# A fused Mamba and attention kernel: PSUM ring of four single banks in place of two double banks

### What is the reference?

```python
def _temporal_experts(xt, idx, qw, qb, kw, kb, vw, vb, pw, pb):
    ...
    logits = jnp.einsum('bthd,bshd->bhts', q, k) * HD ** (-0.5)
    causal = jnp.tril(jnp.ones((T, T), dtype=bool))
    logits = jnp.where(causal, logits, -jnp.inf)
    att = jax.nn.softmax(logits, axis=-1)
    o = jnp.einsum('bhts,bshd->bthd', att, v).reshape(B, T, D)
...
def _cross_mha(q_in, kv_in, in_w, in_b, out_w, out_b):
    ...
    att = jax.nn.softmax(jnp.einsum('bthd,bshd->bhts', q, k), axis=-1)
    o = jnp.einsum('bhts,bshd->bthd', att, v).reshape(B, T, D)
```

### Which lines change?

The ring becomes four uses of one bank. Exponentials are taken one head at a time; so are maxima, but for quads 0 and 4, where they still take two banks. Other steps that need two banks take an even pair of the four. Each bank has its own pair of semaphores. The weighing of four heads comes after two more heads' exponentials in the order; before, it came after four more. The weights' buffer holds eight heads, as before.

```diff
+PAIRED = (0, 4)
...
-    return [(qc, kb, p) for qc in range(CH) for kb in range(3 * qc + 3 if a == TEMPORAL else NB) for p in range(2)]
+    return [(qc, kb, h) for qc in range(CH) for kb in range(3 * qc + 3 if a == TEMPORAL else NB) for h in range(4)]
+def heads_at_once(q):
+
+    return 2 if q in PAIRED else 1
+
+def max_units(q):
+    a, n = TURN[q // 2], heads_at_once(q)
+    return [(h, qb, c) for h in range(0, 4, n) for qb in range(NB) for c in range(qb // 3 + 1 if a == TEMPORAL else CH)]
...
-        for m in range(n + 1):
+        for m in range(n + 2):
             if m < n:
                 steps += [("exp", q, 2 * m), ("exp", q, 2 * m + 1)]
             goal = len(groups) * (m + 1) // n
             for g in groups[given:goal]:
                 steps += [s for s in g if s not in ("max", "top")]
             given = max(given, goal)
-            if m > 0:
-                steps.append(("weigh", q, 2 * m - 2))
+            if m % 2 == 0 and m > 0:
+                steps.append(("weigh", q, 2 * m - 4))
...
+def banks_of(step):
+
+    if step[0] in ("exp", "lvar", "r1", "r2", "denom") or (step[0] == "max" and heads_at_once(step[1]) == 1):
+        return 1
+    return 2
+
+for _s in A_ORDER:
     if _s[0] in RING_STEPS:
-        USE[_s] = len(USE)
+        _n = banks_of(_s)
+        if _n == 2:
+            _at += _at % 2
+        _b = _at % RING_BANKS
+        _count[_b] += 1
+        USE[_s] = (_b, _count[_b])
+        BEFORE[_s] = [_latest[_b + j] for j in range(_n)]
+        for _j in range(_n):
+            _latest[_b + _j] = _s
+        _at += _n
...
     if what == "top":
-        return 0.95 if TURN[step[1] // 2] != TEMPORAL else 0.7
+        return (0.95 if TURN[step[1] // 2] != TEMPORAL else 0.7) * (0.56 if heads_at_once(step[1]) == 1 else 1.0)
...
     if what == "exp":
-        return 0.9
+        return 0.45
...
-                        A(wts[:, n % 4, :, s:C3], PS[:, bank(step):bank(step) + 2, s:C3], ACT.Exp, scale=HD ** -0.5).then_inc(S[READ[step]], 1)
+                        A(wts[:, n % 8, s:C3], PS[:, bank(step), s:C3], ACT.Exp, scale=HD ** -0.5).then_inc(S[READ[step]], 1)
...
-                        reduce(max3[:, qb, 2 * p:2 * p + 2, c], PS[:, b0:b0 + 2, 0:cols], AX.X, ALU.max).then_inc(S[READ[("max", q, i)]], 1)
+                        n = heads_at_once(q)
+                        reduce(max3[:, qb, h:h + n, c], PS[:, b0:b0 + n, 0:cols], AX.X, ALU.max).then_inc(S[READ[("max", q, i)]], 1)
```

More of the change, by code:

```diff
@@ L126, in among @@
     def among(chain, q):
-        left = [k for k in range(len(max_units(TURN[q // 2])))]
+        left = [k for k in range(len(max_units(q)))]
         pairs = (len(left) - sum("max" in g for g in chain)) // 2
@@ L156, in weights @@
             given = max(given, goal)
-            if m > 0:
-                steps.append(("weigh", q, 2 * m - 2))
-                if m == n or units[2 * m][0] != units[2 * m - 2][0]:
-                    steps.append(("read", q, units[2 * m - 2][0]))
+            if m % 2 == 0 and m > 0:
+                steps.append(("weigh", q, 2 * m - 4))
+                if m == n or units[2 * m][0] != units[2 * m - 4][0]:
+                    steps.append(("read", q, units[2 * m - 4][0]))
         return steps
@@ L187 @@
 RING_STEPS = ("lcen", "lvar", "lspread", "r1", "r2", "proj", "v", "max", "turn", "exp", "denom", "inv_spread", "join", "fc1", "fc2")
+RING_BANKS = 4
 USE = {}
+BEFORE = {}
+_count, _latest, _at = [0] * RING_BANKS, [None] * RING_BANKS, 0
+def banks_of(step):
+    if step[0] in ("exp", "lvar", "r1", "r2", "denom") or (step[0] == "max" and heads_at_once(step[1]) == 1):
+        return 1
+    return 2
 for _s in A_ORDER:
     if _s[0] in RING_STEPS:
-        USE[_s] = len(USE)
-FULL = {s: f"full{x % 2}" for s, x in USE.items()}
-READ = {s: f"read{x % 2}" for s, x in USE.items()}
+        _n = banks_of(_s)
[8 more added lines that the diff above has]
+        _at += _n
+for _s, _before in BEFORE.items():
+    _free = [(USE[t or _latest[USE[_s][0] + j]][0], USE[t][1] if t else 0) for j, t in enumerate(_before)]
+    BEFORE[_s] = [(b, max(k for c, k in _free if c == b)) for b, _ in _free]
+FULL = {s: f"full{x[0]}" for s, x in USE.items()}
+READ = {s: f"read{x[0]}" for s, x in USE.items()}
+FREE = {s: [f"read{b}" for b, _ in x] for s, x in BEFORE.items()}
 SLOT_STEPS = ("emb", "cen", "var", "spread", "conv", "z", "dbc", "dt")
@@ L268 @@
     log_waited=0, last_due=0, stack_due=0, out_ready=L * STEPS, y_sum=L * STEPS, gated=L * CH, m_step=29,
[L269 removed]
+    h_saved=1, h_out=16, h_in=16,
+    full0=_count[0], full1=_count[1], full2=_count[2], full3=_count[3], read0=_count[0], read1=_count[1], read2=_count[2], read3=_count[3], l_dev=3, pooled=1, r_wide=1,
     experts_in=16, chosen=2, att_in=2, hi=12, mid=6, low=6, parts_out=288, stack_step=0,
     q_in0=288, q_in1=288, k_in0=288, k_in1=288, split=QUADS, rows_in=QUADS * 48,
[L272 removed]
+    weighed=UNITS // 4, heads_read=QUADS * CH, inv_rows=QUADS,
     h_sum=1, mlp_in=1, mlp_weights=16, stored=16, a_step=54,
@@ L361, in bank @@
         def bank(step):
-            return RING0 + 2 * (USE[step] % 2)
+            return RING0 + USE[step][0]
         def two(step):
@@ L431, in ring_filled, with ring_free @@
         def ring_filled(e, step):
-            return at(e, FULL[step], USE[step] // 2 + 1)
+            return at(e, FULL[step], USE[step][1])
         def ring_taken(e, step):
-            return at(e, READ[step], USE[step] // 2 + 1)
-        def ring_free(e, step):
-            return at(e, READ[step], USE[step] // 2)
+            return at(e, READ[step], USE[step][1])
+        def ring_free(e, step, j):
+            return at(e, FREE[step][j], BEFORE[step][j][1])
         block = ctx.enter_context(nc.Block())
@@ L670, in program @@
                                 pe.wait_ge(S[READ[("join", CROSS, 1)]], ring_taken(ea, ("join", CROSS, 1)))
-                        pe.wait_ge(S[READ[step]], ring_free(ea, step))
+                        pe.wait_ge(S[FREE[step][0]], ring_free(ea, step, 0))
+                        pe.wait_ge(S[FREE[step][-1]], ring_free(ea, step, -1))
                         terms = [(centre, hA if i == 3 else res)]
@@ L721, in program @@
                         a, r = TURN[q // 2], q % 2
-                        p, qb, c = max_units(a)[i]
+                        h, qb, c = max_units(q)[i]
                         if i == 0:
@@ L725, in program @@
                             pe.wait_ge(S[f"k_in{r}"], at(ea, f"k_in{r}", 96 * (q // 2 + 1)))
-                        pe.wait_ge(S[READ[step]], ring_free(ea, step))
+                        pe.wait_ge(S[FREE[step][0]], ring_free(ea, step, 0))
+                        if heads_at_once(q) == 2:
+                            pe.wait_ge(S[FREE[step][1]], ring_free(ea, step, 1))
                         cols = min(C3, P * (qb + 1) - C3 * c) if a == TEMPORAL else C3
                         diag = a == TEMPORAL and c == qb // 3
-                        for j in range(2):
+                        for j in range(heads_at_once(q)):
                             dst = PS[:, base + j, 0:cols]
-                            x = mm(dst, q_stack[0:KQ, r, 2 * p + j, qb * P:(qb + 1) * P], k_stack[0:KQ, r, 2 * p + j, c * C3:c * C3 + cols],
+                            x = mm(dst, q_stack[0:KQ, r, h + j, qb * P:(qb + 1) * P], k_stack[0:KQ, r, h + j, c * C3:c * C3 + cols],
                                    start=True, stop=not diag)
@@ L747, in program @@
                         a, r = TURN[q // 2], q % 2
-                        qc, kb, p = score_units(a)[i]
+                        qc, kb, h = score_units(a)[i]
                         n = first_unit(q) + i
@@ L751, in program @@
                             pe.wait_ge(S["rows_in"], at(ea, "rows_in", 48 * (q + 1)))
-                        pe.wait_ge(S[READ[step]], ring_free(ea, step))
+                        pe.wait_ge(S[FREE[step][0]], ring_free(ea, step, 0))
                         s = max(0, P * kb - C3 * qc) if a == TEMPORAL else 0
                         diag = a == TEMPORAL and kb >= 3 * qc
[L755 to L760, removed]
+                        x = mm(PS[:, base, s:C3], k_stack[0:KQ + 3, r, h, kb * P:(kb + 1) * P],
+                               q_stack[0:KQ + 3, r, h, qc * C3 + s:(qc + 1) * C3], start=True, stop=not diag)
+                        if diag:
+                            x = mm(PS[:, base, s:s + P], ident, mask_k, start=False, stop=True)
                         x.then_inc(S[FULL[step]], 1)
@@ L764, in program @@
                         a = TURN[q // 2]
-                        qc, kb, p = score_units(a)[i]
+                        qc, kb, h = score_units(a)[i]
                         n = first_unit(q) + i
-                        pe.wait_ge(S[READ[("exp", q, i)]], ring_taken(ea, ("exp", q, i)))
-                        pe.wait_ge(S[READ[("exp", q, i + 1)]], ring_taken(ea, ("exp", q, i + 1)))
+                        for j in range(4):
```

(9 more changed lines are left out.)

22 lines of the change are left out of this document (10 added, 12 removed).

### What did one profiled run look like?

One profiled execution on the slowest core, in us unless ns is written; L12 is line 12 of the kernel. 1 busy time (PEld: TensorE's weight loads), 2 busy tenths in 40 slices (PEclk: granted clock), 3 DMA queues, 4 the chain that ended last, 5 costly groups with the idle time before them and its releaser, 6 DMA issues. The chain is left out here.

```text
span 18947.8 us, 198453 instructions
## 1 busy us (share of the span) xinstructions
PE 14157.4 (75%) x62344; PEld 6221.9 (33%) x62344; DVE 10889.5 (57%) x12273; ACT 7466.1 (39%) x10330; POOL 3101.9 (16%) x2596
## 2 busy tenths in 40 slices
PE   5677777777777777777777777777778777777777
PEld 2323333233333333333333332333323333233232
DVE  6746566465665556655565554656546665465633
ACT  2234334443344433434344343443434334343434
POOL 2302122021221112211022120211202112021100
PEclk8778778787777778878787787887878778787778
DMA  1111211111111111110111111111111111111110
GB/s 41 53 23 33 46 35 43 27 30 44 35 45 30 36 33 35 46 35 32 30 35 50 33 33 29 35 47 35 42 22 33 46 36 45 22 33 45 33 35 14
DMA packets 376627, 679.12 MB, mean 36 GB/s; under 512 B 51168, under 2 KB 249824, under 8 KB 373040
## 3 DMA queue, kind: packets, MB, share of 16 engines
q1 hardware_dynamic: 375472, 664.92, 14.7%
HBM read 555.89 MB, written 106.17 MB: 35 GB/s over the span
## 5 line engine op out<-in xcount | busy, mean ns | idle before, releaser
L1162 DVE TENSOR_REDUCE max<-PS 128x2 f32<-128x768 f32 (+2 forms) x4608 | 4080.7, 920 | 5431.3 <-PE PS L731 4735.3
L943 ACT ACTIVATE big<-PS 128x768 f32<-128x768 f32 (+2 forms) x4608 | 3409.2, 782 | 5754.1 <-PE PS L757 4429.5
L731 PE MATMUL PS<-k_stack,big 96*128 96x384 bf16 (+2 forms) x9216 | 2845.5, 409 | 1745.8 <-ACT big L943 797.5
L757 PE MATMUL PS<-big,k_stack 99*128 99x384 bf16 (+2 forms) x9216 | 2533.0, 385 | 777.6 <-DVE max L1162 271.8
L1230 POOL TENSOR_TENSOR ring<-ring 128x768 f32<-128x768 f32 x1536 | 2799.8, 1823 | 1874.3 <-DVE ring L1084 1727.0
L577 PE MATMUL PS<-ring,W 128*128 128x384 f32 x6144 | 2838.2, 592 | 40.5 <-DVE ring L1073 38.7
L836 ACT ACTIVATE ring<-delta,a_neg 128x384 f32<-128x384 f32 x3072 | 1714.7, 608 | 2628.1 <-DVE ring L1084 2603.0
L1084 DVE TENSOR_TENSOR_SCAN ring<-ring,last 128x384 f32<-128x384 f32 x2048 | 2355.2, 1190 | 226.7 <-ACT ring L836 105.6
L775 PE MATMUL PS<-big,v_aug 128*32 128x384 f32 (+2 forms) x18432 | 2334.4, 588 | 0.0
L1225 POOL COPY last<-ring 128x2 f32<-128x2 f32 x1024 | 209.8, 205 | 12464.8 <-DVE ring L1084 12464.8
L731 PEld LDWEIGHTS PS<-k_stack,big 96*128 96x128 bf16 x9216 | 720.2, 108 | 3786.9 <-ACT big L943 1703.0
(11 more groups left out here) (173 smaller groups left out, 11232.1 us busy)
## 6 DMA issues: line engine op xcount, KB each, us to landing
ring<-c_dram SPq DMA_DIRECT2D x1536, 192.0 KB, 3.0
parts_dram<-parts SPq DMA_DIRECT2D x288, 288.0 KB, 2.1
k_stack<-parts_dram SPq DMA_DIRECT2D x576, 144.0 KB, 5.2
big<-parts_dram SPq DMA_DIRECT2D x576, 144.0 KB, 7.5
big<-params SPq DMA_DIRECT2D x16, 3084.0 KB, 11.6
h_dram<-ring SPq DMA_DIRECT2D x16, 576.0 KB, 2.9
hA<-h_dram SPq DMA_DIRECT2D x16, 576.0 KB, 3.7
outT<-xt SPq DMA_DIRECT2D x16, 576.0 KB, 3.2
```

The lines of the kernel that those rows point to most:

```text
L731: x = mm(dst, q_stack[0:KQ, r, 2 * p + j, qb * P:(qb + 1) * P], k_stack[0:KQ, r, 2 * p + j, c * C3:c * C3 + cols], start=True, stop=not diag)
L757: x = mm(PS[:, base + j, s:C3], k_stack[0:KQ + 3, r, h, kb * P:(kb + 1) * P], q_stack[0:KQ + 3, r, h, qc * C3 + s:(qc + 1) * C3], start=Tr ...
L943: A(wts[:, n % 4, :, s:C3], PS[:, bank(step):bank(step) + 2, s:C3], ACT.Exp, scale=HD ** -0.5).then_inc(S[READ[step]], 1)
L1162: reduce(max3[:, qb, 2 * p:2 * p + 2, c], PS[:, b0:b0 + 2, 0:cols], AX.X, ALU.max).then_inc(S[READ[("max", q, i)]], 1)
```

### How long did it take before?

| | before |
|---|---|
| median time | 18927.37 us |
| the profiled execution, its time / its span | 18949.56 us / 18947.8 us |
| TensorE busy | 14157.4 us (75%) |
| VectorE busy | 10889.5 us (57%) |
| ScalarE busy | 7466.1 us (39%) |
| GpSimd busy | 3101.9 us (16%) |
| mean granted TensorE clock | 0.776 |
| maxima on VectorE (line 1162) | 4608 instructions, 4080.7 us |
| exponentials on ScalarE (line 943) | 4608 instructions, 3409.2 us |

### What happened to the run time?

| | before | changed |
|---|---|---|
| median time (3 runs each) | 18927.37 us | 18218.79 us |
| the profiled execution's span | 18947.8 us | 18244.8 us |
| TensorE busy / idle | 14157.4 / 4790.4 us | 13662.9 / 4581.9 us |
| mean granted TensorE clock | 0.776 | 0.809 |

A forecast was written before the change was run, and what follows sets the result against it. The ring of two double banks was taken to bound the kernel where exponentials and maxima alternate. 18927 - 850 (ring waits) + 150 (fixed cost) + 150 (lower clock) gave about 18380 us, range 17900 to 18980.

The forecast's parts named there:

- Half of the 1700 us of ring waits comes back, 850 us: TensorE's waits on the ring of two double banks, some 1700 us or 9% of the span: four single banks halve them.
- About 150 us goes to a lower granted clock: On TensorE over the whole kernel: a denser TensorE may be throttled more, adding about 150 us.
- About 150 us of the added fixed cost lands on the path: Split maxima (about 510 us, VectorE) and exponentials (770 us, ScalarE): mostly idle time, 150 us where scans or exponentials alone run.
- the earlier weighing can make TensorE wait: Where only exponentials run: weighing two heads, not four, after its last exponential can make TensorE wait; no size given.
- The waits are latency of the hand-offs and not length of the reads: Rival at the ring: twice the hand-offs recover little, a third of 1280 us fixed cost lands; about 19300 us, slower 0.15.

### Why the prediction held, and which of its terms were wrong

The forecast was 18380 us with a range of 17900 to 18980; 18218.8 us was measured. The direction, and that halved tiles bring it, held. The sum did not: it gave 700 us to less waiting (850 less 150 of fixed cost) and took 150 us for a lower clock, where TensorE's idle time fell by 208.5 us and its busy time by 494.5 us at a higher clock. Two errors of several hundred us cancelled, and that the total came so near is in part luck.

**Main cause.** Each score tile in PSUM now holds one head and not two (but for the maxima of quads 0 and 4), and is read in 552 ns (maximum) and 493 ns (exponential) in place of 953 and 809 ns, so its bank comes free sooner. With the tiles halved and the order of instructions left as before, the kernel took 18326.6 us: 614 of the 709 us. With the order alone made finer and pairs kept, it took 19000.8 us, which is no gain. Halved tiles in the finer order, with the weighing four heads behind as before, took 18028.0 us, so the finer order adds 299 us, with halved tiles only.

The gain comes by two ways. One is less waiting: with the tiles halved alone, TensorE's idle time fell by 428 us and its busy time by 192 us. The other is the clock: the finer order on top of that took 350 us off the busy time and nothing off the idle time. In the changed kernel the mean granted clock is 0.809, before 0.776, and the same 62344 matmul records took 494.5 us less. That the low clock was costly in the kernel before, and came of too little work, was shown apart: matmuls with zeros (5248 records, 1148.0 us busy), put ahead of the waits of its maxima, raised its clock to 0.832 and shortened it from 18940.8 to 18578.2 us. In the changed kernel as many of them raised the clock by 0.018 only and cost 147 us. What sets the clock in each stage stays open: with exponentials alone halved and all maxima in pairs, TensorE idled 287 us more than before at a mean clock of 0.791.

**"Half of the 1700 us of ring waits comes back, 850 us."** This failed in size. The waits of the maxima's and exponentials' matmuls on reads of the ring went from 1739.8 to 1179.9 us, so 560 us came back, a third; and the weighing got a new wait for exponentials of 367.4 us, which leaves 192.5 us. The maxima's waits for exponentials did go from 797.5 to 124.8 us, but waits for reads of the same kind took their place in part (maxima for maxima 692.1 us, before 585.6; exponentials for exponentials 334.2 us, before 84.9). That a TensorE that runs faster also catches up with its readers sooner may be a part of this; it was not shown apart.

**"About 150 us goes to a lower granted clock."** This failed in sign. It took a busier TensorE for a more throttled one. The clock went up, and busy time fell by 494.5 us. The trace of before had a hint of it: the stage of the exponentials of quad 3, which has no maxima beside them, was idle 5.5 of 81.5 us at a mean clock of 0.951, and the stage of exponentials of quad 1 beside maxima of quad 2, with many short waits, was idle 28.8 of 130.6 us at 0.666.

**"About 150 us of the added fixed cost lands on the path."** The fixed cost was sized well: a halved maximum was put at 557 ns and took 552, an exponential at 488 and took 493. But it was not what cost time. Where exponentials run alone the change lost 12.2 us per sample, some 195 us over 16, near the 150 us by number only: with the weighing put back to four heads after its exponentials the kernel took 18028.0 us and lost nothing there, with as many single exponentials. That the earlier weighing can make TensorE wait was said, but given no price of its own; it was 191 us.

**"The waits are latency of the hand-offs and not length of the reads."** This way to a slower kernel did not come about: with nearly twice the hand-offs of both kinds the kernel is faster. But halving exponentials alone, with all maxima in pairs, took 18979.2 us, so that half of the change, with the early weighing in it, gained nothing: the waits on reads of the ring ahead of maxima and exponentials stayed at 1752.4 us.

### What carries over to other kernels?

When TensorE shares a small PSUM ring with slower readers, price the short waits twice: once as idle time, and once through the granted clock of the stage. Compare the clock of stages with and without such waits before deciding what a split is worth. When tiles are split, count the distance between producer and consumer in work and not in steps: the weighing that moved from four heads behind its exponentials to two cost 191 us here, a quarter again of what the change gained. And look at all users of the ring: with the exponentials alone split, its waits did not shrink (1752.4 us against 1739.8). Splitting the maxima alone was not tried.

### What did the runs show of the hardware that was not expected?

Adding 2624 float32 matmuls of 128 columns (5248 records, 1148.0 us busy) to the kernel before made it 363 us faster and TensorE's total busy time 166.6 us shorter. The granted clock fell to 1.2 GHz in a stretch where TensorE was busy for 3.5 to 3.9 of every 5 us with waits of under 0.8 us between, so the fall came without a long pause. In the same stage, exponentials of quad 1 beside maxima of quad 2, the mean clock was 0.69 before, 0.84 in the changed kernel and 0.88 in the kernel before with fillers. More waiting did not always go with a lower clock: with exponentials alone halved TensorE idled 5077.7 us, before 4790.4 us, at a mean clock of 0.791 against 0.776.
